# A state-space and FFN sandwich: the preparation ahead of the token tiles rearranged, and a band matrix copied inside SBUF

## The edit

- The band is copied straight from the one-partition row `kz` in SBUF to `band` by one transfer whose source rows overlap; the way over a DRAM scratch (a write, a wait, a read) is gone. This transfer now stands in SyncE's queue ahead of the bias transfers, before it stood behind them.
- `blo`, the low part of the bias that those transfers carry, is computed in the squaring loop (step 11) and no longer behind it; so is the memset of one row block of `axb`, which moves to the start, with that of `epsc`.
- The constants `e2` and `identf` get a semaphore of their own, so that VectorE's early step `hrot` waits for these two and not for all seven constants.
- ScalarE gets two one-column activations, an Exp and a Sqrt, ahead of and behind the early Exps; the results are not read.
- `ln1_finish(0)` moves from step 11 of the squaring loop to step 13.

```diff
-    kz_t = nc.dram_tensor("kz_scr", [1, 640], BF16)
@@ sync
-            s.dma_start(out=e2s[:, :], in_=cin["e2"]).then_inc(d_cst, 16)
-            s.dma_start(out=idsf[:, :], in_=cin["identf"]).then_inc(d_cst, 16)
+            s.dma_start(out=e2s[:, :], in_=cin["e2"]).then_inc(d_rot, 16)
+            s.dma_start(out=idsf[:, :], in_=cin["identf"]).then_inc(d_rot, 16)
...
+            s.wait_ge(v_kz0, 1)
+            s.wait_ge(a_kz, 1)
+            s.dma_start(out=band[:, :], in_=bass.AP(kz, 0, [[640, 1], [1, P], [1, CH]])).then_inc(d_band, 16)
             s.wait_ge(v_bias, 1)
             for r, src in [(0, bhi), (1, blo)]:
                 s.dma_start(out=bias_scr[r:r + 1, :].rearrange("1 (p c) -> p c", p=P), in_=src[:, :]).then_inc(d_bias, 16)
             s.wait_ge(d_bias, 48)
             s.dma_start(out=bstk[96:98, :], in_=bias_scr).then_inc(d_bias, 16)
-            s.wait_ge(v_kz0, 1)
-            s.wait_ge(a_kz, 1)
-            s.dma_start(out=bass.AP(kz_t, 0, [[640, 1], [1, 640]]), in_=kz[:, :]).then_inc(d_kz, 16)
-            s.wait_ge(d_kz, 16)
-            s.dma_start(out=band[:, :], in_=bass.AP(kz_t, 0, [[1, P], [1, CH]])).then_inc(d_band, 16)
@@ tensor
-            t.wait_ge(d_cst, 16 * 7)
+            t.wait_ge(d_cst, 16 * 5)
             first_transposes(0)
             t.wait_ge(d_band, 16)
@@ vector
+            v.memset(epsc[:, :], EPS).then_inc(v_eps, 1)
+            v.memset(axb[3 * RANK:BK, :], 1.0).then_inc(v_one, 1)
...
-            v.wait_ge(d_cst, 16 * 7)
+            v.wait_ge(d_rot, 32)
             ts(hrot[:, :], e2s[:, :], col(10), OP.mult)
...
-            v.memset(epsc[:, :], EPS).then_inc(v_eps, 1)
             for i in range(N_SQ):
...
                 if i == 11:
+                    v.wait_ge(a_bias, 1)
+                    v.tensor_tensor(out=blo[:, :], in0=b128[:, :], in1=bhi[:, :], op=OP.subtract).then_inc(v_bias, 1)
+                if i == 13:
                     ln1_finish(0)
                 if 12 <= i < 16:
                     k = i - 12
+                    if k == 0:
+                        v.wait_ge(d_cst, 16 * 5)
...
             v.tensor_copy(out=ob[:, :], in_=psq[1][:, :]).then_inc(v_ob, 1)
-            v.memset(axb[3 * RANK:BK, :], 1.0).then_inc(v_one, 1)
-            v.wait_ge(a_bias, 1)
-            v.tensor_tensor(out=blo[:, :], in0=b128[:, :], in1=bhi[:, :], op=OP.subtract).then_inc(v_bias, 1)
             first_evacs(0)
@@ scalar
+            s.wait_ge(v_eps, 1)
+            s.activation(out=cols[:, 13:14], in_=epsc[:, :], func=AF.Exp)
             s.wait_ge(d_col, 48)
             s.activation(out=cols[:, 0:1], in_=lscs[:, :], func=AF.Exp, scale=-1.0).then_inc(a_exp, 1)
             s.activation(out=cols[:, 1:2], in_=lscs[:, :], func=AF.Exp).then_inc(a_exp, 1)
             s.activation(out=xo[:, CH:CH + 1], in_=ctcs[:, :], func=AF.Identity, scale=0.5).then_inc(a_ct, 1)
+            s.activation(out=cols[:, 14:15], in_=epsc[:, :], func=AF.Sqrt)
...
-            s.wait_ge(v_eps, 1)
             s.wait_ge(v_l1, 1)
             s.activation(out=sd1[:, 0:1], in_=mv1[:, 1:2], func=AF.Sqrt, bias=epsc[:, :]).then_inc(a_sd1, 1)
             norm1(0)
```

More of the change, by code:

```diff
@@ L198, in sem @@
             return e(nc.semaphore(name))
-        d_cst, d_col, d_row, d_pb = sem("d_cst"), sem("d_col"), sem("d_row"), sem("d_pb")
-        d_kz, d_band, d_bias = sem("d_kz"), sem("d_band"), sem("d_bias")
+        d_cst, d_rot, d_col, d_row, d_pb = sem("d_cst"), sem("d_rot"), sem("d_col"), sem("d_row"), sem("d_pb")
+        d_band, d_bias = sem("d_band"), sem("d_bias")
         d_la, d_lb, d_lsh = sem("d_la"), sem("d_lb"), sem("d_lsh")
```

## The program it belongs to

```python
def s4(u):                       # u: (8192, 4096), after a layernorm
    K = s4_kernel(Lambda, p, q, B, Ct, step, 4096)     # 4096 taps
    y = irfft(rfft(u, 8192) * rfft(K, 8192))[..., :4096]
    return y + D * u

def ffn(x):
    base = x @ kernel + bias
    A_eff, B_eff = gate @ lora_A, gate @ lora_B        # one of 16 LoRAs per batch
    return base + (x @ A_eff.T) @ B_eff.T + (x @ lora_A_shared.T) @ lora_B_shared.T

x = x + layernorm(s4(layernorm(x)))
x = x + layernorm(ffn(layernorm(x)))
```

## Baseline

| | before |
|---|---|
| median of 3 runs | 773.97 us |
| profiled execution | 774.82 us |
| span of its slowest core | 773.3 us |
| TensorE busy | 639.6 us (83%) |
| VectorE, ScalarE, GpSimd busy | 292.5, 253.4, 141.9 us |
| DMA moved | 131.72 MB at 170 GB/s |
| first convolution product starts | 90.84 us |

### Profiler output for the unedited kernel

The page is one execution under the profiler, slowest core; times in us unless marked ns, Lnnn a source line. Parts: engine busy times, 40 slices in busy tenths (PEclk is TensorE's granted clock), DMA queues, the critical chain, the costliest instruction groups (busy, mean ns, idle before and its releaser), DMA issues.

```text
span 773.3 us, 11059 instructions; the slowest of 8 cores (763.8 to 773.3 us)
## 1 busy us (share of the span) xinstructions
PE 639.6 (83%) x3767; PEld 343.1 (44%) x3767; DVE 292.5 (38%) x678; ACT 253.4 (33%) x443; POOL 141.9 (18%) x270
## 2 busy tenths in 40 slices
PE   0783337557887887989999999999999899999992
PEld 0771225535565555544444444444444344444441
DVE  3452177683977886520011011011011323333443
ACT  1030176476767777510002011011011222333332
POOL 1200000530000000019434434438621000000000
PEclk9985578798999999999999999999999899999997
DMA  6999423797454513319999989999999399988884
GB/s 199 182 148 160 123 108 109 165 212 169 151 191 145 183 30 123 123 31 155 146 160 204 128 110 173 122 120 177 159 167 260 138 291 300 273 256 244 254 268 158
DMA packets 59391, 131.72 MB, mean 170 GB/s; under 512 B 11748, under 2 KB 44966, under 8 KB 54182
## 3 DMA queue, kind: packets, MB, share of 16 engines
q0 software_dynamic: 42176, 42.48, 42.2%
q1 hardware_dynamic: 17160, 88.52, 35.6%
HBM read 129.39 MB, written 44.06 MB: 224 GB/s over the span
## 4 chain that ended last, share of the span: by engine, by line
PE 73%; DVE 9%; DMA 7%; issue 6%; ACT 3%; SPq 1%; DVEq 0%; ACTq 0%; POOL 0%; POOLq 0%
PE pffn L601 25%; PE pffn L627 19%; PE pff L538 7%; PE pconv L498 4%; PE pffn L608 3%; DMA lbuf<-wk 3%; DMA bias_scr<-blo 2%; PE ptr L517 2%; DVE n2fm L763 2%; DVE ya L845 2%; ACT ya L1000 1%; PE psq L434 1%; DMA gq<-gateq 1%; PE pconv L503 1%; PE pax L522 1%
## 5 line engine op out<-in xcount | busy, mean ns | idle before, releaser
L601 PE MATMUL pffn<-lbuf,n2fm 128*128 128x512 bf16 x896 | 194.0, 379 | 1.2 <-DVE fst L882 1.2
L397 POOL DMA_DIRECT2D lbuf<-wk x192 | 102.4, 614 | 424.5 <-PE pff L538 184.9
L601 PEld LDWEIGHTS pffn<-lbuf,n2fm 128*128 128x128 bf16 x896 | 87.6, 98 | 107.2 <-issue 1.7
L627 PE MATMUL pffn<-w,n2fm 128*128 128x512 bf16 x512 | 114.6, 382 | 0.0
L902 DVE TENSOR_SCALAR_CACHE_REDUCE fst<-pffn 128x512 f32<-128x512 f32 x32 | 22.1, 691 | 207.1 <-PE pffn L612 206.6
L1028 ACT ACTIVATE fjunk<-fst 128x512 bf16<-128x512 f32 x32 | 20.2, 630 | 206.4 <-DVE fst L902 206.4
L627 PEld LDWEIGHTS pffn<-w,n2fm 128*128 128x128 bf16 x512 | 50.5, 99 | 62.0 <-issue 2.5
L627 PE MATMUL pffn<-lbuf,n2fm 128*128 128x512 bf16 x256 | 57.8, 381 | 3.8 <-DMA lbuf<-wk 3.7
L538 PE MATMUL pff<-lbuf,n2fm 128*128 128x512 bf16 x256 | 56.6, 379 | 1.1 <-DVE fst L882 1.1
L845 DVE SCALAR_TENSOR_TENSOR ya<-xb,ds,pconv 128x512 f32<-128x512 f32 x64 | 47.1, 736 | 19.4 <-PE pconv L498 13.3
L908 DVE TENSOR_SCALAR_CACHE_REDUCE fr<-pffn 128x512 f32<-128x512 f32 x24 | 16.6, 691 | 97.6 <-PE pffn L629 84.6
(11 more groups left out here) (189 smaller groups left out, 677.0 us busy)
## 6 DMA issues: line engine op xcount, KB each, us to landing
lbuf<-wk POOLq DMA_DIRECT2D x192, 128.0 KB, 11.9
xb<-u SPq DMA_DIRECT2D x8, 2048.0 KB, 10.7
x_scr<-xb SPq DMA_DIRECT2D x8, 2048.0 KB, 7.5
f_scr<-fst SPq DMA_DIRECT2D x40, 256.0 KB, 7.5
x1a<-x_scr SPq DMA_DIRECT2D x5, 2048.0 KB, 12.4
fr<-f_scr SPq DMA_DIRECT2D x8, 1280.0 KB, 11.4
y<-x1a SPq DMA_DIRECT2D x20, 512.0 KB, 4.0
w<-wk POOLq DMA_DIRECT2D x64, 128.0 KB, 11.5
```

The source lines that it names most:

```text
L397: g.dma_start(out=lbuf[:, 512 * f:512 * f + 512], in_=wk[P * f:P * f + P, col0:col0 + 512]).then_inc(d_w[f], 16)
L601: i = t.matmul(out=pffn[t2][:, :], lhsT=fmcol(f, t2), rhs=lbuf[:, 512 * f:512 * f + 512], start=(f == 0), stop=False)
L627: t.matmul(out=pffn[n % 8][:, :], lhsT=fmcol(f, t2), rhs=wsrc[:, 512 * f:512 * f + 512], start=(f == 0), stop=False)
```

## On the chip

The kernel now needs 2.8% less time.

The changed kernel takes 0.972 of the time before, with a 95% interval of 0.9698 to 0.9742: 21.7 us less (0.028 of 773.84). Of five timed executions two, at 778.51 and 841.72 us, fell in a slower state of the chip and are left out of every comparison; the other three took 751.48 to 752.15 us.

A forecast was written before the change was run, and what follows sets the result against it. The prediction took the chain of preparation, then band, to set the time before the first convolution. With 18 us saved from taps to band and 5 to 6 ahead, 23 to 24 together, it gave 750 us, between 742 and 760.

The forecast's parts named there:

- sum of 23 to 24 us: Ahead of the first convolution: 18 us saved from taps to band plus 5 to 6 us in the preparation before it.
- The main cause: Before the first convolution: the band lands at 89.0 us, behind the bias write and DRAM trip; removing these leaves one transfer.
- "About 10 us" for the new transfer: From taps to band: one transfer among LoRA loads takes about 10 us against 27.8 before, 18 saved; called the doubtful term.
- "5 to 6 us" ahead of the taps: In the preparation: hrot's wait, the Sqrt and Exp loads, and memset and bias arithmetic together save 5 to 6 us.
- The wait of VectorE's early step `hrot` and the Exp's function load: In the preparation: the chain loses hrot's 2.3 us wait and, by estimate, about 1.28 us for the Exp's load.
- The Sqrt's load: In the preparation ahead of the taps: ScalarE's load of the Sqrt function leaves the chain, 1.28 us saved.
- The 1 us of memset and bias arithmetic: Behind the squarings: memset and bias arithmetic leave the chain, about 1 us, counted in the 5 to 6 us.
- A sum of independent terms: Ahead of the first convolution: the preparation's 5 to 6 us and the band's 18 us simply add.
- "All moves forward as a block": Behind the first convolution: TensorE is busy 448.48 of 473 us from 300 us on, so little should swallow the gain.
- The strongest other way: At the band transfer: one-partition reads behind LoRA packets take 25 us or more, only 5 or 6 us remain, about 768 us.

## Looking back

### Why the prediction was right

The prediction gave 750 us with a range of 742 to 760; the kernel took 751.5 to 752.2 us. Its sum of 23 to 24 us stands against 22.8 in the span of the profile and 21.7 in the timed runs.

**The main cause** is as it was named: the first convolution no longer waits for a band matrix that stands in SyncE's queue behind the write of the bias and a trip through DRAM. The band lands at 66.2 us instead of 89.0, the first convolution starts 22.74 us earlier on the slowest core, and from there to the end both kernels take the same 682.4 to 682.5 us. Step by step from the kernel before, the time fell by 7.8 us with the two band transfers put ahead of the bias, by 6.5 more with the copy inside SBUF in their place (14.3 together), and by 7.4 more with the faster squarings; the starts of the first convolution say the same (8.1, 7.3 and 6.6 us). The intervals of the single runs are some 2 us to either side, so that the three parts are alike in size and not ranked by these runs.

**"About 10 us" for the new transfer: right in kind, 2 short.** It took 12.2 us, and 0.8 us of copying the taps out of PSUM stand ahead of it, so that 14.8 us were saved between the end of the taps' product and the band and not 18. The prediction put the length down to the traffic of the LoRA loads. That is half of it: with the second LoRA matrix loaded after the band, the transfer took 6.6 us, and the kernel 746.8 us. In traffic 128 rows of 1 KB took 9.5 to 13.1 us on all cores of the kernels that issue them before 71 us, out of DRAM as out of SBUF. The Trainium skill, "DMA: Bandwidth & Descriptors", section "Queues, rings and completion order", says that each DMA engine takes turns between the queues at packet granularity; the traces agree in so far as the LoRA loads went on until 81 us and the band was through at 66.2.

**"5 to 6 us" ahead of the taps: 2 to 3 too small, with one term counted twice and one missing.** The wait of VectorE's early step `hrot` and the Exp's function load were to give 3.6 us; they gave 4.1 by the first squaring (25.49 to 21.37 us), and no run parts the two. The Sqrt's load was to give 1.28 us; the gain grows by 0.9 across it, as TensorE's wait shrank from 1.36 to 0.45 us. The 1 us of memset and bias arithmetic stood behind the taps and ahead of the bias's write, and so lay within the 27.8 us from the taps to the band (61.18 to 89.0) already. At the end of the taps' product the gain is 7.9 us. Of the rest 0.4 came among the squarings up to the Sqrt's load and 2.5 behind it, where the granted clock was at 0.50 before and at 1.00 after; the clock was not in the forecast. A core of the old preparation whose clock stayed at 1.00 needed 8.1 us from the squaring behind the Sqrt's load to the end of the taps' product, the slowest core before 10.7. How much of the 2.5 the change brings each time is open: the mean over the cores of that stretch was 9.6 to 10.7 us in three kernels with the old preparation and 8.2 to 8.7 in five with the new.

**The closeness of the sum is partly luck:** the misses, 3 us over between taps and band and 2 to 3 under ahead of them, cancel.

**A sum of independent terms: not what the kernel does.** The forecast added the preparation's gain to the band's. Alone, the faster squarings are worth 2.0 us, because the bias's write then fills the time (17.2 us of waiting for it, and 4.9 for the taps' row); with the band out of the bias's way they are worth 7.4. And the preparation with its early bias arithmetic is worth 12.1 by itself and 7.4 on top of the new band transfer, since both take the same wait away. The two could be added here because the prediction put the squarings in front of a band that no longer waits for the bias.

**"All moves forward as a block": right.** The stretch from 300 us on before and from 277 us on after has the same 473 us, TensorE busy for 448.5 and 446.7 of them. No later wait took the gain back.

**The strongest other way,** a transfer of 25 us or more out of one partition, did not come: it took 12.2 us.

### What to carry to other kernels

In a queue that runs in program order, look at what stands ahead of the transfer that the chain waits for: here a bias that no product reads for another 100 us and more held the taps for 19.2 us (61.9 to 81.1); moving it behind was worth 7.8 us in the kernel before, and letting it go out earlier, by one vector instruction, about 10 us on top of the faster squarings. The band's short transfer took about twice its own time while bulk loads filled the DMA engines (12.2 us against 6.6), so hold back loads that nobody needs yet (another 4.4 us here, 26.1 less 21.7). And do not add the gains of two changes that remove the same wait; run them apart.

### What was not expected of the hardware

- A transfer's length depended on traffic and number of trips, hardly on the source. One row of 1280 bytes to DRAM took 1.6 to 2.8 us in emptied queues and 5.0 to 7.3 among the LoRA packets; 128 rows of 1 KB took 3.7 to 6.0 and 9.5 to 13.1 us out of DRAM, 6.5 to 6.6 and 11.3 to 12.4 out of a single SBUF partition.
- Traffic does not fix the length either: issued at 43.5 to 44.9 us among the same loads, the write of the bias took 5.6 to 6.2 us on five cores and 14.9 to 17.9 on three, against 5.7 to 5.8 with idle queues. What tells the cores apart is open.
- The granted clock differed between cores that did the same work. Behind the same wait of 1.36 us it fell to 0.50 on the slowest core before and stayed at 1.00 on a core of the kernel with the band transfer alone; with the new preparation, whose longest wait there is about 0.8 us, the taps' product still took over 1.6 us, and not 1.02, on 13 of 40 cores. What decides it is not settled here.
- Not settled: in the run with all of the change but the band the cores started apart (first convolution at 73.8 to 82.0 us, by the two lengths of the bias's write), and its slowest core needed 674.7 us from there to the end instead of 682.4. Windows of 80 us at the start of the tile-by-tile stage, on that core and on the slowest one of the kernel after, show where:

```profile
550.00:630.00 80.00, 79.41 (x368) 35.82 (x367) 22.51 (x52) 20.84 (x41) 6.36 (x12) 1.00 0.90 242
```

```profile
540.00:620.00 80.00, 75.76 (x331) 33.40 (x337) 21.93 (x50) 20.26 (x39) 5.70 (x11) 0.96 0.88 225
```

TensorE there is busy 79.4 us at full clock instead of 75.8 at 0.96, with 242 GB/s instead of 225. Whether cores that stand apart take less of the memory from each other was not tried.
